# Indirect scatters without a bounds check, routing by marked values, constants loaded in groups

## What was changed

Both scatters lose their bounds check. `slots` grows so that each expert has room for every token, and `y4` gets rows past the end, where the places that no token filled are written. The routing marks chosen experts by replacing their value, and the weights stay unnormalized until VectorE divides them in the second stage. The scores are cut by region: VectorE takes two slots of five (the diagonal blocks), ScalarE the other three, and neither waits for the other. The last stage adds the four rows on VectorE and GpSimd, with eight banks and the reciprocal root three sequences behind. The constants arrive in three groups, each with its own semaphore. The diff, cut to its core:

```diff
-    slots = nc.dram_tensor("slots", [NE * CAP, ROW], FP32, kind="Internal").ap()
+    slots = nc.dram_tensor("slots", [NE * NTOK, ROW], FP32, kind="Internal").ap()
-    y4 = nc.dram_tensor("y4", [NTOK * TOPK, D], FP32, kind="Internal").ap()
+    y4 = nc.dram_tensor("y4", [(NTOK + CAP) * TOPK + NE, D], FP32, kind="Internal").ap()
...
# scatter of token rows, GpSimd, first stage
-                    in_=ROWS[f.par][:, tile, :], in_offset=None, bounds_check=last_slot, oob_is_err=False,
+                    in_=ROWS[f.par][:, tile, :], in_offset=None,
# scatter of results, GpSimd, second stage
-                        in_=OUTB[q][:, tile, :], in_offset=None, bounds_check=past_last, oob_is_err=False,
+                        in_=OUTB[q][:, tile, :], in_offset=None,
...
# mask_group, VectorE
+                if j not in DIAGONAL:          # DIAGONAL, WIDE, REST = (0, 2), (1, 3), 4
+                    return
-                nc.vector.scalar_tensor_tensor(out=dst, in0=src, scalar=0.0, in1=mask, op0=ALU.max, op1=ALU.mult
-                                               ).then_inc(relu_dve, 1)
+                for side in range(SIDES):
+                    last = nc.vector.scalar_tensor_tensor(
+                        out=att_diagonal(hg, side, h),
+                        in0=SC[:, 2 * (s % 2) + side, :].rearrange("p (k q) -> p k q", k=TILES),
+                        scalar=0.0, in1=CAUSAL[:, 0:P].unsqueeze(1).to_broadcast([P, TILES, P]),
+                        op0=ALU.max, op1=ALU.mult)
+                last.then_inc(relu_dve, 1)
...
# relu_group, ScalarE
-                act.wait_ge(relu_dve, SLOTS * b.n + s + 1)
+                if j in DIAGONAL:
+                    return
+                act.wait_ge(sc_ready, SLOTS * b.n + s + 1)
...
# scores, TensorE: 16 matmuls a group of heads become 32, over the same 5120 columns
+                if j in DIAGONAL:
+                    for key in range(TILES):
+                        for side in range(SIDES):
+                            last = block(DIAGONAL.index(j), side, key * P, key, key, 1)
+                elif j in WIDE:
+                    for key in range(2):
+                        for side in range(SIDES):
+                            last = block(WIDE.index(j), side, 2 * P * key, key, 2, 2)
                 else:
+                    for h in range(2):
+                        for key in (0, 2):
+                            for side in range(SIDES):
+                                last = block(h, side, 2 * P * h + P * (key // 2), key, key + 1, 1)
...
# routing, VectorE (the steps group_eq, top_eq, over, rws, chosen and GpSimd's exs, sw, wm and row products go)
-                            last = nc.vector.max_index(IX[:, t, :], M8[:, t, :], ML[:, t, :])
+                            last = nc.vector.match_replace(MR[:, t, :], M8[:, t, :], ML[:, t, :], OUT_OF_REACH)
-                        nc.vector.tensor_reduce(SEL[:, 0:TILES, :], EQE[:, :, :, :], AX, ALU.max
+                        nc.vector.tensor_scalar(SEL[:, 0:TILES, :], MR[:, :, :], OUT_OF_REACH, None, ALU.is_ge
-                        last = nc.vector.tensor_tensor(PB[:, :, :], POS[:, :, :],
-                                                       SLOT0[:, :].unsqueeze(1).to_broadcast([P, TILES, NE]),
-                                                       ALU.add)
-                        last = nc.vector.tensor_tensor(PV[:, :, :], PO[:, :, :], SEL[:, 0:TILES, :], ALU.mult)
...
# second stage, VectorE
+                nc.vector.reciprocal(RSUM[r][:, :], LIST[q][:, :, SUM_AT]).then_inc(rsum_ready, 1)
+                nc.vector.scalar_tensor_tensor(out=WT[q][:, :], in0=LIST[q][:, :, W_AT + e], scalar=-1.0,
+                                               in1=RSUM[r][:, :], op0=ALU.mult, op1=ALU.mult).then_inc(wt_ready, 1)
...
# last stage
-    SUM_BANK = [SC[:, i, :] for i in range(4)]
+    SUM_BANK = [*T_BANK, *H1_BANK, *H3_BANK, *OUT_BANK]
-                if b > 0:
-                    rstd(b - 1)
+                if b >= 3:
+                    rstd(b - 3)
+                    nc.vector.tensor_tensor(y[:, :, 0, :], y[:, :, 0, :], y[:, :, 2, :], ALU.add
+                                            ).then_inc(four_ready, 1)
-                nc.tensor.matmul(SUM_BANK[b % DEEP], IDENT[:, :], y[:, :, 0, :], start=False, stop=False)
-                nc.tensor.matmul(SUM_BANK[b % DEEP], IDENT[:, :], y[:, :, 2, :], start=False, stop=True
+                nc.tensor.matmul(SUM_BANK[b % SUMS], IDENT[:, :], y[:, :, 0, :], start=False, stop=True
```

More of the change, by code:

```diff
@@ L228, in build, with att_head, att_diagonal, att_wide @@
         sc_ready, relu_act, relu_dve = sem("sc_ready"), sem("relu_act"), sem("relu_dve")
+        def att_head(hg, side, h):
+            return ATT[hg % 2][:, SIDES * side + h, :]
+        def att_diagonal(hg, side, h):
+            return att_head(hg, side, h).rearrange("p (k q) -> p k q", k=TILES)[:, :, 0:P]
+        def att_wide(hg, h):
+            return ATT[hg % 2][:, h::2, 2 * P:8 * P].rearrange("p s (k q) -> p s k q", k=2)[:, :, :, 0:2 * P]
+        def att_rest(hg):
+            return ATT[hg % 2][:, :, :].rearrange("p s (k q) -> p (s k) q", k=2)[:, :, P:2 * P]
         pv_done, o_saved, ot_done, ctx_ready = sem("pv_done"), sem("o_saved"), sem("ot_done"), sem("ctx_ready")
@@ L250, in build, with by_side @@
-        CONST_IN = 16 * len(consts)
-        SETUP_POOL, SETUP_DVE = 16, 12
+        (x2_ready, t4_done, x2T_ready, logits_done, lg_ready, nrmax_ready, ex_ready, sel_ready, counts_done,
+         pos_ready, row_ready, id_ready, idx_ready) = (sem(n) for n in (
+            "x2_ready", "t4_done", "x2T_ready", "logits_done", "lg_ready", "nrmax_ready", "ex_ready", "sel_ready",
+            "counts_done", "pos_ready", "row_ready", "id_ready", "idx_ready"))
+        def by_side(dst, src):
+            return [(dst[SIDES * 32 * i:SIDES * 32 * (i + 1), :],
+                     src.rearrange("(d h i) o -> i d h o", d=DH, i=SIDES)[i]) for i in range(SIDES)]
@@ L260, in _ @@
             sp.dma_start(X[0][:, :, :], x_v[0]).then_inc(x_in[0], 16)
-            for dst, src in consts[0::2]:
-                sp.dma_start(dst, src, allow_slow_non_contiguous=True).then_inc(const_in, 16)
+            for dst, src in first_sp:
+                sp.dma_start(dst, src, allow_slow_non_contiguous=True).then_inc(first_in, 16)
+            for dst, src in qkv_sp:
+                sp.dma_start(dst, src, allow_slow_non_contiguous=True).then_inc(qkv_in, 16)
+            for dst, src in rest_sp:
+                sp.dma_start(dst, src, allow_slow_non_contiguous=True).then_inc(rest_in, 16)
             def iteration(b):
@@ L280, in iteration @@
                     after(sp, sc_ready, SLOTS * (c.n - 1))
[L281 to L286, removed]
+                    if c.n < 2:
+                        sp.wait_ge(stacks_zeroed, 2 * (c.n + 1))
+                    for part in range(3):
+                        for stack, parts, order, ready in (
+                                (QS, QP, PARTS_Q, (q01_ready, q2_ready, q3_ready)),
+                                (KS, KP, PARTS_K, (k01_ready, k2_ready, k3_ready))):
                             sp.wait_ge(ready[part], c.n + 1)
@@ new lines, in _, with set_up @@
+            nc.vector.memset(KS[0][:, :, :], 0.0).then_inc(stacks_zeroed, 1)
+            def set_up(n, s):
+                if (n, s) == (-2, 18):
+                    dve.wait_ge(first_in, FIRST_IN)
+                    nc.vector.tensor_tensor(SFW[:, :], SFT[:, :], MASKT[:, :], ALU.mult).then_inc(sfw_ready, 1)
+                if (n, s) == (-1, 1):
+                    dve.wait_ge(qkv_in, QKV_IN)
+                    for i, weight in enumerate((WQ, WK)):
+                        nc.vector.tensor_copy(weight[:, :].rearrange("p (i d h) -> p i d h", i=SIDES, d=DH),
+                                              H1[:, i, 0:D].rearrange("p (d h i) -> p i d h", d=DH, i=SIDES)
+                                              ).then_inc(qk_weights, 1)
+                if (n, s) == (-1, 9):
+                    nc.vector.memset(QS[1][:, :, :], 0.0).then_inc(stacks_zeroed, 1)
+                    nc.vector.memset(KS[1][:, :, :], 0.0).then_inc(stacks_zeroed, 1)
+                if (n, s) == (-1, 10):
+                    nc.vector.memset(O[:, :], 0.0).then_inc(setup_dve, 1)
+                    for i in range(2):
+                        nc.vector.memset(VONE[i][:, :, :, DH:DH + 1], 1.0).then_inc(setup_dve, 1)
+                    nc.vector.memset(ALLONE[:, :], 1.0).then_inc(setup_dve, 1)
+                    nc.vector.memset(SEL[:, :, :], 0.0).then_inc(setup_dve, 1)
+                    nc.vector.memset(FILL[:, :, :], 0.0).then_inc(stacks_zeroed, 1)
+                if (n, s) == (-1, 18):
+                    dve.wait_ge(stacks_zeroed, 5)
+                    dve.wait_ge(setup_pool, SETUP_POOL)
+                    nc.vector.memset(FILL[:, :, SUM_AT], 1.0).then_inc(setup_dve, 1)
```

(107 more changed lines are left out.)

320 lines of the change are left out of this document (135 added, 185 removed).

## What the kernel has to compute

```python
x = layernorm(x + attn_block(x))            # 3 layernorms, 16 heads of 8,
#   att = relu(q k^T / sqrt(8)) * causal;  att /= att.sum(-1) + 1e-9
scores = softmax(x @ wg.T)                  # 32 experts in 8 groups of 4
keep   = the 4 groups with the largest maximum
w, idx = top 4 of the scores in those groups;  w /= w.sum() + 1e-9
pos    = running count of each expert over all tokens; dropped at pos >= 1280
y[tok] += w * (silu(xe @ w1) * (xe @ w3)) @ w2     # for each place of each expert
out = layernorm(x + y + shared_expert(x))
```

## Baseline

| | value |
|---|---|
| median of 3 runs | 1379.32 us (1371.39 to 1386.19) |
| profiled execution, its own time | 1373.54 us |
| its span in the trace | 1371.6 us |
| TensorE matmul busy | 1001.2 us (73%) |
| GpSimd busy | 898.3 us (65%) |
| VectorE busy | 764.1 us (56%) |
| ScalarE busy | 530.7 us (39%) |
| indirect DMA instructions, lines 349 and 1080 | 257.6 us in 256, 311.0 us in 320 |
| granted TensorE clock, mean | 0.89 of full speed |

### One profiled run, no edit

One profiled execution on the slowest core, in us unless ns is written; L12 is line 12 of the kernel. 1 busy time (PEld: TensorE's weight loads), 2 busy tenths in 40 slices (PEclk: granted clock), 3 DMA queues, 4 the chain that ended last, 5 costly groups with the idle time before them and its releaser, 6 DMA issues. The chain is left out here.

```text
span 1371.6 us, 21519 instructions
## 1 busy us (share of the span) xinstructions
PE 1001.2 (73%) x6736; PEld 564.0 (41%) x6736; DVE 764.1 (56%) x2789; ACT 530.7 (39%) x931; POOL 898.3 (65%) x1014
## 2 busy tenths in 40 slices
PE   1578877978887888888888540599787787882175
PEld 0224434434443443344344320477665665661021
DVE  4346786677777777777777540254443443331075
ACT  0356654554455455545545210233222222220033
POOL 4423455776777677667666667377777777777565
PEclk9999999999999999999999765799899899897598
DMA  2576776542544254334333111766446445331493
GB/s 56 140 197 182 186 203 163 164 118 85 141 114 122 85 143 111 111 101 113 112 102 112 55 61 53 202 187 193 122 129 180 118 139 168 111 92 36 143 379 117
DMA packets 232221, 183.30 MB, mean 134 GB/s; under 512 B 20934, under 2 KB 211528, under 8 KB 232112
## 3 DMA queue, kind: packets, MB, share of 16 engines
q1 hardware_dynamic: 123232, 96.29, 24.4%
q10 hardware_dynamic: 86352, 48.08, 12.9%
q0 software_dynamic: 22528, 37.56, 8.9%
HBM read 63.43 MB, written 97.81 MB: 118 GB/s over the span
## 5 line engine op out<-in xcount | busy, mean ns | idle before, releaser
L1080 POOL DMA_INDIRECT y<-OUTB,IDS x320 | 311.0, 972 | 116.6 <-issue 95.3
L719 ACT ACTIVATE ATT<-SC 128x512 f32<-128x512 f32 (+1 forms) x320 | 218.3, 684 | 302.0 <-DVE ATT L495 295.6
L349 POOL DMA_INDIRECT slots<-ROWS,IDX x256 | 257.6, 1006 | 68.6 <-issue 68.4
L495 DVE SCALAR_TENSOR_TENSOR ATT<-SC,CAUSAL 128x512 f32<-128x512 f32 (+1 forms) x320 | 184.1, 576 | 103.0 <-PE SC L861 102.4
L898 PE MATMUL O<-ATT,VONE 128*9 128x512 f32 (+3 forms) x2048 | 186.2, 460 | 0.3 <-ACT OSB L724 0.3
L861 PE MATMUL SC<-QS,KS 64*128 64x512 bf16 (+3 forms) x1024 | 130.5, 316 | 18.4 <-DMA KS<-KP 14.5
L1118 ACT ACTIVATE SH<-SC 128x256 f32<-128x256 f32 (+1 forms) x128 | 62.8, 490 | 205.2 <-PE LA L1229 152.3
L1237 PE MATMUL LC<-W,HT 128*128 128x128 f32 x384 | 63.7, 310 | 56.5 <-DVE HT L1171 56.5
L331 POOL TENSOR_TENSOR VE<-MV,EPS 128x4 f32<-128x4 f32 x64 | 13.3, 207 | 125.1 <-DVE MV L465 124.6
L861 PEld LDWEIGHTS SC<-QS,KS 64*128 64x128 bf16 x1024 | 34.6, 95 | 141.6 <-ACT ATT L719 64.4
L1237 PEld LDWEIGHTS LC<-W,HT 128*128 128x128 f32 x384 | 59.3, 218 | 79.0 <-DVE HT L1171 70.0
(11 more groups left out here) (173 smaller groups left out, 2023.4 us busy)
## 6 DMA issues: line engine op xcount, KB each, us to landing
LIST<-slots SPq DMA_DIRECT2D x32, 805.0 KB
slots<-FILL ACTq DMA_DIRECT2D x64, 322.0 KB, 4.4
y<-FILL ACTq DMA_DIRECT2D x32, 512.0 KB
Y<-y SPq DMA_DIRECT2D x16, 1024.0 KB, 9.6
QS<-QP SPq DMA_DIRECT2D x96, 128.0 KB
KS<-KP SPq DMA_DIRECT2D x96, 128.0 KB
W<-in_w_dram SPq DMA_DIRECT2D x96, 64.0 KB
slots<-FILL ACTq DMA_DIRECT2D x32, 161.0 KB
```

The source lines that it names most:

```text
L349: pool.indirect_dma_start(out=slots[:, :], out_offset=bass.IndirectOffsetOnAxis(ap=IDX[f.par][:, tile, k:k + 1], axis=0), in_=ROWS[f.par][ ...
L495: nc.vector.scalar_tensor_tensor(out=dst, in0=src, scalar=0.0, in1=mask, op0=ALU.max, op1=ALU.mult).then_inc(relu_dve, 1)
L719: nc.scalar.activation(dst, src, ACT.Relu).then_inc(relu_act, 1)
L1080: pool.indirect_dma_start(out=y4[:, :], out_offset=bass.IndirectOffsetOnAxis(ap=IDS[q][:, tile:tile + 1], axis=0), in_=OUTB[q][:, tile, :] ...
```

## A guess before measuring

It took TensorE as next limit in attention, GpSimd's scatters in the drain and expert stage, and VectorE next in the last stage; 35 + 8 + 35 + 6 + 4 = 88 us took 1379 to about 1290 us, range 1210 to 1350.

## On the chip

Change in run time: -4.4%.

The kernel after takes 1319.14 us (median of 4 runs, 1317.04 to 1322.71) against 1380.98 us for the kernel before in the same comparison. The ratio is 0.9562, with a 95% interval of 0.9505 to 0.962: about 60 us less, inside the range and 29 us above the predicted 1290 us. The profiled execution took 1318.5 us, with a span of 1316.7 us, 54.9 us shorter than before.

What follows compares the result with a forecast made beforehand.

Steps and rivals of the forecast that it cites:

- The expert stage, 35 us expected: 320 result scatters on GpSimd make 407 us; unchecked they save 35 us, an estimate between nothing and 62 us.
- if a fifth, 62 us go: Expert stage: if the bounds check is a fifth of the 972 ns scatter, 62 us go, near what TensorE allows.
- That GpSimd sets the pace: Expert stage: GpSimd sets the time with 320 scatters of 972 ns, about 0.3 us of issue after each, 407 us.
- The attention stage, 35 us expected: ScalarE starts without VectorE's masks, VectorE and GpSimd lose routing work; TensorE, at 85%, limits next; about 35 us saved.
- of the 15% that TensorE stands idle I count a third: Attention stage: a third of TensorE's 15% idle time goes, about 35 us over some 730 us.
- The feared 60 ns for each of 1024: Attention stage, way to a slower kernel: 1024 extra score matmuls each cost some 60 ns on TensorE; slower had 0.08.
- the 1395 us named with it: Whole kernel: unchecked scatters cost as much and extra matmuls take all gains back, ending about 1395 us; slower had 0.08.
- The drain, 8 us expected: Between the stages GpSimd drains the last scatters, busy 41.8 of 60 us; shorter routing saves about 8 us.
- The last stage, 6 us expected: A step takes 4.19 us between reciprocal roots; without the round trip 6 us go over 16 sequences, an estimate.
- The round trip: Last stage: with the round trip gone from each step, VectorE's adds and sums come next as limit.
- The start, 4 us expected: Start of the program: the first constants arrive earlier, saving 4 us, an estimate.
- The sum of 88 us: Whole kernel: 35 + 8 + 35 + 6 + 4 = 88 us saved, from 1379 to about 1290 us.

## Review

### Why the prediction was right, and where it was not

The direction and the range were right, and the causes were weighed wrongly. The main cause of the 60 us is three changes other than the bounds check: constants awaited in groups (11 to 15 us: with every engine made to wait for all of them the kernel took 1334.23 us instead of 1319.14 us), a shorter routing (15 to 19 us: 1334.14 us with the old one put back) and a last stage without a round trip in each step (13 to 15 us: 1334.50 us with the old one put back). The bounds check, taken alone out of the kernel before, gave 6 to 7 us (ratio 0.9955, 0.9934 to 0.9976). The split of the scores gave nothing that shows: with the old scores put back the kernel took 1312.91 us, less than 1319.14 us. With the split's 6 to 11 us taken off, these add up to some 38 to 46 us of 60 us.

What undoing one change at a time does not find lies at least partly in the stretch from the first to the last score matmul, 12.7 us shorter by the profile. TensorE's idle time in it fell from 116.7 to 105.9 us, and was 107.6 us with the old routing alone put back and 101.9 us with the old scores alone put back, but 115.1 us with both: by the profiles either change takes most of this, and the second adds nothing. The times of the whole kernel do not show it (1334.14 us with the old routing, 1334.15 us with the old routing and the old scores), so how the two share it is open. Check, constants and last stage together, with the old routing and the old scores, gave 43 to 46 us, more than their single sizes of 30 to 37 us. By the stages of its profile they gave 34 us, and its four executions spread from 1325.41 to 1339.17 us, so the excess is not shown to be more than that spread.

- **The expert stage, 35 us expected, 3.6 us measured.** The step that failed was the price of the check: the prediction put it between nothing and a fifth of a scatter ("if a fifth, 62 us go") and counted 35 us. A scatter took 972 ns checked and 960 or 961 ns unchecked, so the check is 11 or 12 ns, 1.1%. That GpSimd sets the pace was right: 320 scatters every 1.26 us make 403.6 us, the whole stage. No row showed the price, and half of the possible gain was put in for it.
- **The attention stage, 35 us expected, 12.7 us measured.** The failed step was "of the 15% that TensorE stands idle I count a third". From 100 to 700 us TensorE's idle time went from 96.5 to 86.3 us, a tenth. ScalarE's 121.9 us of waiting for VectorE did vanish, but it had cost the stage nothing that shows: with the old scores, and that wait, put back the kernel took 1312.91 us instead of 1319.14 us. Where TensorE had waited 17.6 and 13.2 us for two results of VectorE, it then waited 20.8 us for ScalarE's ReLU and 19.2 us for the token rows that VectorE normalizes (6.7 us before).
- **The price of the extra matmuls.** The feared 60 ns for each of 1024 did not appear as busy time: the score matmuls took 130.5 us as 1024 and 130.0 us as 2048 over the same columns. If the split cost anything, it came otherwise. No row had shown the 60 ns, and the sum does not give the 1395 us named with it: without the check's 35 us there are 53 us of gain against 61 us of matmuls, which ends at 1387 us.
- **The drain, 8 us expected, 12.1 us measured.** The mechanism was right: GpSimd's own list sets the time there, and products and waits between the sets of scatters were taken off it. With the old routing put back the drain is 95.0 to 96.5 us again, against 85.6 us; with the check alone taken away it was 94.6 us instead of 97.7 us.
- **The last stage, 6 us expected, 12.7 us measured.** The round trip was named rightly, and so was VectorE as the next limit: the chain of waits passes over its sums, and it is busy 31.65 of 32 us, with GpSimd at 31.29 us beside it. The term was mis-sized: 6 us over 16 sequences, worked out from no row, is a step shorter by 0.4 us, and the step went from 4.19 to 3.27 us. 15 steps of 0.92 us are 13.8 us.
- **The start, 4 us expected, 13.3 us measured.** The first statistics started at 14.45 us before and at 5.11 us after, since only the input has to be there. Waiting for all constants again moves the first score by 10.8 us and the end with it. The size is good to some 4 us, since the old wait for the constants ended at 12.90 us in one profile and at 17.28 us in another. The other 2.5 us of the earlier start (the zeroing of the stacks moved from GpSimd to VectorE, queries and keys copied by turns) were not measured apart.

The errors had opposite signs: 54 us too much for the two long stages, 20 us too little for the start, the drain and the last stage. The sum of 88 us was half as large again as the 60 us measured.

### What to carry to other kernels

Price an option of an instruction from a row that has it and one that has not; where no row does, the chance that it is free belongs in the central number. A wait that takes two fifths of an engine's time is worth only what the engine that sets the stage gets from its end, so look at what the busiest engine waits for, in its order. Here the start, the drain and the last stage each had one short chain that nothing hid, and what was taken off it reached the end, within the noise (10.8 us later at the first score made 11 to 15 us, 11.8 us more in the last stage 13 to 15 us). In the long stages another engine, or TensorE's next wait, took most of a gain.

### What the runs showed of the hardware

An operation of VectorE with two inputs in SBUF took longer where it ran beside a 128x512 sum on GpSimd. In the last stage the small shift (128x4) took 1089 ns and VectorE's sum of two rows (128x512) 663 ns before; in the kernel after they take 151 ns and 1298 ns. The groups of the last stage, before:

```profile
L1187 DVE SCALAR_TENSOR_TENSOR FSHIFT<-FMV,FRSTD 128x4 f32<-128x4 f32 x16 | 17.4, 1089 | 19.5 <-POOL FRSTD L1091 19.5
...
L1181 DVE TENSOR_TENSOR Y<-Y 128x512 f32<-128x512 f32 x16 | 10.6, 663 | 52.0 <-DMA Y<-y 52.0
```

and after:

```profile
L1199 DVE TENSOR_TENSOR Y<-Y 128x512 f32<-128x512 f32 x16 | 20.8, 1298 | 49.9 <-DMA Y<-y 49.9
...
L1212 DVE SCALAR_TENSOR_TENSOR FSHIFT<-FMV,FRSTD 128x4 f32<-128x4 f32 x16 | 2.4, 151 | 1.2 <-POOL FRSTD L1104 1.1
```

The timelines show what ran beside them. Before, the shift starts just behind GpSimd's sum:

```profile
1318.29 1.26 POOL L1096 TENSOR_TENSOR Y<-Y 128x512 f32<-128x512 f32 x1
1318.35 1.22 DVE L1187 SCALAR_TENSOR_TENSOR FSHIFT<-FMV,FRSTD 128x4 f32<-128x4 f32 x1 [1.19 <-POOL FRSTD L1091]
```

After, the shift runs beside GpSimd's small root (1270.96 us, 1.34 us long), and it is VectorE's sum that meets GpSimd's next sum (1272.28 us, 1.26 us long):

```profile
1271.35 0.15 DVE L1212 SCALAR_TENSOR_TENSOR FSHIFT<-FMV,FRSTD 128x4 f32<-128x4 f32 x1
...
1272.63 1.46 DVE L1199 TENSOR_TENSOR Y<-Y 128x512 f32<-128x512 f32 x1
```

Where VectorE's sum started first, at the beginning of the stage, it took 0.69 us, and it was GpSimd's sum that took 1.76 us instead of 1.26 us:

```profile
1254.24 0.69 DVE L1199 TENSOR_TENSOR Y<-Y 128x512 f32<-128x512 f32 x1 [47.54 <-DMA Y<-y]
1254.30 1.76 POOL L1110 TENSOR_TENSOR Y<-Y 128x512 f32<-128x512 f32 x1 [6.88 <-DMA Y<-y]
```

So much of the 0.9 us of the shift was not saved: it moved to the operation that now meets GpSimd's sum. The Trainium skill, page "SBUF — State Buffer", section "Who interferes with whom", says that a VectorE instruction with two SBUF inputs contends with a GpSimd instruction that reads SBUF. The trace agrees beside GpSimd's 128x512 sum, with 1089 against 151 ns for the same small instruction; beside the small root, whose inputs are in SBUF as well, the shift shows no such wait.

The rows past the end, written now and dropped before, raised the bytes of the scatters' queue from 37.56 MB to 42.11 MB in the kernel before without its checks, and to 42.24 MB in the kernel after, whose rows are one value wider. The stretch of the result scatters did not get longer for it (403.5 us in the kernel before without checks, 403.6 us in the kernel after, 407.2 us with checks).
